# Key and query loads of a 16-head attention: fewer and larger transfers, each row read twice by one of them

### What is the reference?

```python
q = (x1 @ wq.T).reshape(b, n, HEADS, HEAD_DIM).transpose(0, 2, 1, 3)
k = (x2 @ wk.T).reshape(b, m, HEADS, HEAD_DIM).transpose(0, 2, 1, 3)
v = (x2 @ wv.T).reshape(b, m, HEADS, HEAD_DIM).transpose(0, 2, 1, 3)
dots = jnp.einsum('bhnd,bhmd->bhnm', q, k) * SCALE
attn = jax.nn.softmax(dots, axis=-1)
out = jnp.einsum('bhnm,bhmd->bhnd', attn, v)
```

### What does the change do?

The order of the stacks changes from (head of the pair, part) to (part, head of the pair). In the new order the rows of the upper 64 partitions of `k4` repeat those of the lower 64, and the two copies of a query part lie under one another. One load then reads the rows of DRAM twice, by a source with a leading dimension of 2 and stride 0. A batch has two key loads (of 128 partitions) in place of eight (of 32), and four query loads (of 32 partitions) in place of eight (of 16). The constants in the waits follow.

```diff
                 cut = slice(NHP // 2 * part, NHP // 2 * (part + 1))
-                for odd in range(2):
-                    for r in range(2):
-                        at = 64 * odd + 2 * DH * r
-                        sp.dma_start(k4[b % 2][at:at + 2 * DH, cut].bitcast(f32),
-                                     kx_dram[b, odd].rearrange("l (d h) c -> (l d) h c", d=DH)[:, cut]) \
-                            .then_inc(s(f"c_k4_{b % 2}{part}"), 16)
+                rows = kx_dram[b].rearrange("o l (d h) c -> (o l d) (h c)", d=DH)[:, CEV * cut.start:CEV * cut.stop]
+                sp.dma_start(k4[b % 2][:, cut].rearrange("p h c -> p (h c)").bitcast(f32),
+                             rows.unsqueeze(0).to_broadcast([2, 4 * DH, CEV * NHP // 2])).then_inc(s(f"c_k4_{b % 2}{part}"), 16)
 
             def load_q(b):
                 if b >= 2:
                     sp.wait_ge(s("c_st"), NJ * NG * (b - 1))
                 for odd in range(2):
                     for hl in range(2):
-                        for copy in range(2):
-                            at = 64 * odd + 2 * DH * hl + DH * copy
-                            sp.dma_start(q4[at:at + DH, b % 2, odd].rearrange("p h t -> p (h t)").bitcast(f32),
-                                         qx_dram[b, odd, hl].rearrange("(d h) t -> d (h t)", d=DH)) \
-                                .then_inc(s(f"c_q4_{b % 2}"), 16)
+                        at = 64 * hl + 2 * DH * odd
+                        rows = qx_dram[b, odd, hl].rearrange("(d h) t -> d (h t)", d=DH)
+                        sp.dma_start(q4[at:at + 2 * DH, b % 2, odd].rearrange("p h t -> p (h t)").bitcast(f32),
+                                     rows.unsqueeze(0).to_broadcast([2, DH, NHP * T])).then_inc(s(f"c_q4_{b % 2}"), 16)
...
                 if h % (NH // 2) == 0:
-                    pe.wait_ge(s(f"c_k4_{b % 2}{2 * h // NH}"), 64 * (b // 2 + 1))
+                    pe.wait_ge(s(f"c_k4_{b % 2}{2 * h // NH}"), 16 * (b // 2 + 1))
                 if h == 0:
-                    pe.wait_ge(s(f"c_q4_{b % 2}"), 128 * (b // 2 + 1))
+                    pe.wait_ge(s(f"c_q4_{b % 2}"), 64 * (b // 2 + 1))
```

### What did one profiled run look like?

One profiled execution on the slowest core, in us unless ns is written; L12 is line 12 of the kernel. 1 busy time (PEld: TensorE's weight loads), 2 busy tenths in 40 slices (PEclk: granted clock), 3 DMA queues, 4 the chain that ended last, 5 costly groups with the idle time before them and its releaser, 6 DMA issues.

```text
span 535.8 us, 9449 instructions
## 1 busy us (share of the span) xinstructions
PE 497.8 (93%) x3452; PEld 337.3 (63%) x3452; DVE 275.7 (51%) x664; ACT 184.8 (34%) x428; POOL 161.2 (30%) x180
## 2 busy tenths in 40 slices
PE   9989898999998958999999988899999899999991
PEld 8556654454556637888878777787866575444441
DVE  3367561212227554556576886988654226123352
ACT  1333231211114433555555554556662104100000
POOL 2230123011126042422342462543201477000242
PEclk9999999999999997999999999999999999999997
DMA  5999994499877694887555209300000154011100
GB/s 138 268 274 294 404 345 126 158 342 389 330 244 209 159 258 103 226 206 192 155 153 130 63 1 332 140 2 4 1 1 1 41 162 118 26 34 57 27 11 24
DMA packets 52588, 82.33 MB, mean 154 GB/s; under 512 B 10910, under 2 KB 41126, under 8 KB 52541
## 3 DMA queue, kind: packets, MB, share of 16 engines
q1 hardware_dynamic: 45788, 69.05, 43.5%
q0 software_dynamic: 5776, 12.13, 7.2%
q10 hardware_dynamic: 976, 0.53, 0.5%
HBM read 66.87 MB, written 15.15 MB: 153 GB/s over the span
## 4 chain that ended last, share of the span: by engine, by line
PE 74%; DVE 13%; issue 5%; DMA 2%; ACT 2%; POOL 2%; POOLq 0%; SPq 0%; DVEq 0%; ACTq 0%
PE pb L1553 69%; DVE nmx L1322 2%; DVE nmx L1414 1%; DVE hN L1113 1%; POOL xs_dram L657 1%; DVE prob L1417 1%; PE pb L1994 1%; DMA hN<-yt_dram 1%; PE pb L1761 1%; DVE ctxbuf L1344 1%; PE pb L1563 1%; DVE x L1265 1%; PE pb L1725 1%; DMA xs_dram<-arena,slot 1%; PE pb L1851 1%
## 5 line engine op out<-in xcount | busy, mean ns | idle before, releaser
L1553 PE MATMUL pb<-split 128*100 128x362 f32 (+2 forms) x320 | 77.2, 326 | 10.2 <-issue 7.1
L1322 DVE TENSOR_REDUCE nmx<-pb 100x1 f32<-100x361 f32 x128 | 62.3, 525 | 34.7 <-PE pb L1553 34.4
L1553 PE MATMUL pb<-ring,big 128*116 (+1 forms) x232 | 76.8, 578 | 0.0
L1553 PEld LDWEIGHTS pb<-split 128*100 128x100 f32 (+2 forms) x320 | 55.6, 181 | 19.8 <-issue 9.8
L989 ACT ACTIVATE big<-pb 121x400 f32<-121x400 f32 (+1 forms) x96 | 48.1, 504 | 28.5 <-PE pb L1553 25.9
L1553 PEld LDWEIGHTS pb<-ring,big 128*116 128x116 f32 (+1 forms) x232 | 31.2, 162 | 42.0 <-issue 40.9
L722 POOL TENSOR_TENSOR shift<-consts,nmx 100x400 fp32r<-100x400 f32 x32 | 28.2, 882 | 82.6 <-DVE nmx L1322 76.4
L1553 PE MATMUL pb<-big,arena 121*32 121x100 f32 (+3 forms) x1072 | 45.1, 265 | 1.7 <-ACT arena L836 1.2
L1553 PEld LDWEIGHTS pb<-big,arena 121*32 121x32 f32 (+3 forms) x1072 | 29.8, 114 | 14.6 <-issue 3.6
L1553 PE MATMUL pb<-shift 100*121 100x400 f32 (+1 forms) x96 | 35.0, 365 | 0.2 <-POOL shift L722 0.2
L1553 PE MATMUL pb<-hT,wgu 128*128 128x400 f32 (+1 forms) x100 | 33.0, 469 | 1.3 <-DVE big L1207 1.0
(11 more groups left out here) (277 smaller groups left out, 836.1 us busy)
## 6 DMA issues: line engine op xcount, KB each, us to landing
ring<-in_L_ffn_gate_up_proj SPq DMA_DIRECT2D x12, 1024.0 KB, 9.5
split<-kx_dram SPq DMA_DIRECT2D x64, 181.0 KB, 3.9
ring<-in_L_ffn_down_proj SPq DMA_DIRECT2D x12, 512.0 KB, 6.9
kx_dram<-split POOLq DMA_DIRECT2D x16, 362.0 KB, 4.9
ctxbuf<-in_L_ffn_gate_up_proj SPq DMA_DIRECT2D x4, 1024.0 KB, 9.1
ring<-in_L_ffn_W_experts SPq DMA_DIRECT2D x4, 1024.0 KB, 12.4
ctxbuf<-in_ctxT SPq DMA_DIRECT2D x10, 361.0 KB
split<-qx_dram SPq DMA_DIRECT2D x64, 50.0 KB, 2.1
```

The costliest lines, as they stand in the source:

```text
L1322: nc.vector.tensor_reduce(nmx[:, t % 4, q:q + 1], PB[SB[n % 3]][0:T, 0:CTX], AX.X, ALU.max, negate=True) \
L1553: return nc.tensor.matmul(o, l, r, start=start, stop=stop)
```

### How fast was the old version?

| | us |
|---|---|
| median of 3 runs (lowest to highest) | 539.88 (535.42 to 540.3) |
| profiled execution | 537.77 |
| its span in the trace | 535.8 |
| TensorE matmuls busy | 497.8 (93% of the span) |
| VectorE busy | 275.7 (51%) |
| ScalarE busy | 184.8 (34%) |
| GpSimd busy | 161.2 (30%) |
| DMA packets of SyncE's queue, as a share of 16 DMA engines | 43.5% |

### What was predicted before the run?

The prediction took DMA, with every new load on two engines, to bound the kernel: 171 us before the loads + 306 us of loads + 239 us after = 716 us, taken as 712 us for larger packets, range 655 to 800 us.

### What happened to the run time?

Run time went up by 33.9%.

| | before | after |
|---|---|---|
| median, us | 539.12 (4 runs) | 721.0 (719.38 to 722.86, 4 runs) |
| span of the profiled execution, us | 535.8 | 717.6 |
| TensorE matmuls busy, us | 497.8 (93%) | 532.3 (74%) |

The ratio of the times is 1.339, with a 95% interval of 1.334 to 1.345: the kernel became a third slower. The page of the kernel after shows where. Its lines are TensorE's busy time, the span in 40 slices of 17.9 us (busy tenths, granted clock, DMA share, GB/s), the group of the score matmuls with the idle time before it, and the two kinds of loads that the change touches.

The account below looks back on a forecast made before the run.

Parts of the forecast that it names:

- The bound moves from TensorE to the loads: In the stretch TensorE works almost without a gap, 202 to 321 us, DMA would become the bound in place of TensorE.
- Two engines a load, the same two each time: If transfers are dealt out along the outermost dimension, every new key and query load sits on the same two DMA engines.
- 306 us for 15.1 MB, from 24.7 GB/s of one engine: Key and query loads: two engines at 49.4 GB/s together need 306 us, where the loads before fit into 126 us.
- 239 us of work after the last load: End of the kernel: the last load is followed by 535.8 - 296.6 = 239 us of work.
- Larger packets: New loads: larger packets help a little, so 712 us for 716 us; in the rival, four heads' keys replace shorter packets.
- rival forecast: All 16 engines share each load; most of batch 1's 7.05 us wait goes; 534 us, chance 0.11 for faster by over 1%.

### Why was the prediction right?

The main cause: each new load reads its rows twice by an outermost dimension of two, and the chip carried it on two of the sixteen DMA engines. At the end of the stretch, when little but the last of these loads was under way, SyncE's queue kept 12.4% of sixteen engines busy, all queues together moved 52 GB/s, and each key load ended with two completions. With loads of the same number, size and bytes, but the rows outermost and the keys' two copies (the queries' two parts) inside them, the kernel took 530.9 us for 721.0 us, and a key load has sixteen completions. With half of the rows read four times, by an outermost dimension of four, the kernel took 588.7 us in one run, at 25.7% and 107 GB/s.

- *The bound moves from TensorE to the loads.* This step was right. In the stretch of these loads TensorE had almost no gap; after the change it idled for 157.2 us ahead of its score matmuls, and the chain that ended last went through the key loads.
- *Two engines a load, the same two each time.* Right, and it carried the forecast. It was read off the access pattern, as a condition; none of the rows read from the trace of the kernel before showed such a load. The Trainium skill, DMA: Bandwidth & Descriptors, Rules for kernel authors, says that a leading zero-stride broadcast of c copies keeps the DMA to at most c engines, and advises a dimension that is a multiple of 16 outermost. The traces agree, with 12.4% for two copies, 25.7% for four, and 5.6 us for a key load with 64 rows outermost.
- *306 us for 15.1 MB, from 24.7 GB/s of one engine.* The rate was a little low: with two engines at work each moved 26 GB/s, so 15.1 MB would take 291 us. But first issue to last landing was 316 us. The sum took the loads to run without a pause, and that step was wrong by some 25 us. The packets of the trace show where: in 15 us of the 316 no packet of these loads was under way, and in another 18 us one alone, which is half of the pair. One pause is plain, and short: the queries' first load waited until 204.6 us for a store of the queries, but the two engines moved keys until 203.3 us, and the next packet of a load came at 206.1 us. What held the loads in the rest of that time, waits ahead of their issue or other traffic on the two engines, was not taken apart.
- *239 us of work after the last load.* The forecast counted it from the end of the last load's issue; from its landing at 487.7 us, 229.9 us were left. With the first issue at 171.7 us the parts are 171.7 + 316 + 229.9 = 717.6 us, the span. The sum forecast was 716 us, and the two errors, ten too few and nine too many, nearly cancelled by luck; the 712 us that was then given, for the sake of larger packets, was further off than the sum.
- *Larger packets.* Wrong, both in that correction of 4 us and in the rival forecast of a gain, where longer pieces of keys were to replace shorter ones. The pages count 52,541 - 41,126 = 11,415 packets from 2 to 8 KB before and 50,588 - 39,173 = 11,415 after: the pieces of keys were as long before. What fell is the count under 512 B, by 10,910 - 8,957 = 1,953.
- *The rival forecast: all sixteen engines share each load, most of the 7.05 us that TensorE waits before the first scores of batch 1 goes, 534 us.* This is what the form with the copies inside does: 530.9 us, and in its trace TensorE waits at no place of this stretch for more than 1.0 us at a time. With the rows of the change, but each read once by four key and eight query loads a batch, the kernel took 539.4 us, as before the change. So fewer loads gained some 8 us there, how much of it by the shorter issue was not taken apart; the place of one dimension lost it.

TensorE's lower clock reads as a consequence, not a cause. From 230 to 300 us it was granted 0.67 on average, between the levels of 1.2 and 2.4 GHz, after waits of up to 32.5 us; its busy time over the span rose by 34.5 us, 32 us of it while the loads set the pace. In the form with the copies inside it waits for none of these loads, and its clock over the span is 0.98, as in the kernel before.

### What carries over to other kernels?

Before several DMAs become one, look at the outermost dimension of the source: here one of two kept a load on two engines, and one of four on four. A key row could be read twice by one load at no loss once the copies stood inside the rows and the other operand's rows were put in the fitting order. When loads move at an even, small fraction of the usual rate, with a DMA share near a whole number of sixteenths, suspect that they are on that many engines: so it was here at 12.4% and at 25.7%.

### What did the runs show of the hardware?

- Other transfers of the same queue suffer with the slow ones. A store of 50 KB, 3.2 us from issue to landing before, landed 15.05 us after its issue when key loads on two engines were under way ahead of it. Most of it had landed long before: of the 64 completions of the four stores of batch 0's queries, 56 came by 192.4 us, and the last eight, two a store, from 203.9 to 204.6 us, right after the second key load landed at 203.8 us. The stores waited for their share on the two crowded engines.
- Issuing slows down too: the median time of one issue of these loads on SyncE rose from 0.42 us to 3.2 us, and a weight load behind them took 11.47 us to issue, for 0.42 us before. Fewer issues did not save SyncE any time.
- Stores of another queue were not held up so. GpSimd's stores of keys took 4.9 us from issue to landing in the median, before and after, and while four of them ran, the rate rose to 397 GB/s in a slice and fell back to about 53. The DMA view of the kernel after shows it from 214 to 240 us, in 40 slices:

```profile
GB/s 10 49 39 38 32 36 66 53 53 79 53 53 53 348 307 359 196 47 62 49 53 169 397 285 359 56 47 47 53 65 47 47 56 53 53 53 53 53 53 53
...
kx_dram<-split POOLq DMA_DIRECT2D x4, 362.0 KB, 6.4
```
